# Cross-attention and LoRA feed-forward: keys ahead of the transposes of x, identity matmuls in TensorE's early waits, new orders of loads and queues

## The chip, the cores and the metric

The kernel runs on the 8 cores of one Trainium2 chip. Each core gets two of the 16 batch entries and does the whole computation for them; no core waits for another. The metric is device microseconds of the slowest core, as the median of several runs. TensorE's clock has two levels, 1.2 and 2.4 GHz; the profile's "clock" or PEclk is the granted share of the full one.

## The reference

```python
def xattn(x, context, mask, Wq, Wkv, Wo, bo):      # 16 heads of 64, x and context 256 x 256
    q = x @ Wq
    k, v = jnp.split(context @ Wkv, 2, axis=-1)
    sim = jnp.einsum('bhid,bhjd->bhij', q, k) * SCALE
    sim = jnp.where(mask, sim, max_neg)
    sim = jnp.clip(sim, -5.0, 5.0)
    attn = softmax(sim)
    return (attn @ v) @ Wo + bo                    # heads merged
def ffn(x):                                        # base and LoRA of the top-1 of 8 experts
    top1 = argmax(softmax(x @ gate_W.T + gate_b))
    base = x @ wi_W.T + wi_b
    inter = relu(base + (x @ lora_A[top1].T) @ lora_B[top1].T)
    return inter @ wo_W.T + wo_b
x = x + tanh(g_xattn) * xattn(layernorm(x), ctx, mask, ...)
x = x + tanh(g_ffn) * ffn(layernorm(x))
```

## The kernel before

Every fp32 product is made of three matmuls of rounded parts: each operand is split into a rounded "hi" and the remainder "lo", and hi·hi, hi·lo and lo·hi are summed in PSUM. ScalarE makes the hi part (`hi:wk 0.1` is the hi part of piece 1 of Wk, `k 0.1` the evacuation of a product), VectorE or GpSimd the remainder (`lo:wk 0.1`). A step `name b.k` belongs to batch entry b and piece k.

The steps are: `ctx` (context loaded, split), `x_stats`, `x_rstd`, `x_norm` (layernorm of x), `xT` (four 128x128 transposes on TensorE against an identity), `q`, `k` (four pieces of 12 matmuls each), `v` (four pieces of 6 matmuls of 512 columns), `scores` (8 head pairs), `clip` (VectorE), `probs` (two Exp on ScalarE, then the remainder on GpSimd, or half of it on VectorE where VECTOR_ORDER names it), `apply` (12 matmuls into `o_ps`), `den` and `norm` (division by the sums), `o`, `wo`, then the feed-forward part: `x2...`, `gateT`, `gate`, `choose`, `downT`, `up`, `add_lora`, `y`.

Each engine walks through a list of such steps written out by hand: TENSOR_ORDER, SCALAR_ORDER, VECTOR_ORDER, GPSIMD_ORDER, and SYNC_ORDER for the loads, which all go through one queue. An engine does its steps strictly in this order and waits on semaphores where a step needs another engine's result, so a step that waits holds everything behind it. `q`, `k`, `v` and `xT` take turns in the two PSUM banks `g_ps`, in TensorE's order; a bank is free again when the remainder of its last product has been made (`FREES`, line 294). Matmuls on `s_ps` are scores, on `o_ps` apply. TensorE begins with WARM_UP = 11 matmuls of the identity with itself (line 610); the trace has two records for each of them.

Of the kernel before, what the change touches and what calls it, by code (L numbers as in the profile page):

```python
# [13 lines left out]

TENSOR_ORDER = (
# [9 lines left out]

SCALAR_ORDER = (
# [9 lines left out]

VECTOR_ORDER = (
# [10 lines left out]

GPSIMD_ORDER = (
# [5 lines left out]

SYNC_ORDER = (
# [4 lines left out]


def in_order(text):

    steps = []
    for entry in text.split(","):
        what, at = entry.split()
        b, k = at.split(".")
        steps.append((what, int(b), int(k)))
    return steps  # L70


def gated_cross_attention_and_lora_ffn(nc, x, ctxT, small, Wq, Wk, Wv, Wo, gateA, wiT, woT, lora_rows, out):
# [25 lines left out]
    TENSOR, SCALAR, VECTOR, GPSIMD, SYNC = [  # L99
        in_order(text) for text in (TENSOR_ORDER, SCALAR_ORDER, VECTOR_ORDER, GPSIMD_ORDER, SYNC_ORDER)]  # L100
# [3 lines left out]
    with ExitStack() as ctx:  # L104
        def sb(name, shape, dt=F32):
            return ctx.enter_context(nc.sbuf_tensor(name, shape, dt))
# [11 lines left out]
        wq = pair_of("wq", [128, KC, INNER])  # L118
        wk = pair_of("wk", [128, KC, INNER])
        wv = pair_of("wv", [128, KC, INNER])  # L120
        wo = pair_of("wo", [128, NP, D])
        wi = pair_of("wi", [128, KC, F])
        wf = pair_of("wf", [128, FC, D])
# [4 lines left out]
        ident = sb("ident", [128, 128])  # L128
# [15 lines left out]
        xT = pair_of("xT", [128, KC, T])  # L144
# [13 lines left out]
        v = pair_of("v", [128, JC, NP, 3, DH])  # L158
# [5 lines left out]
        probs = sb("probs_hi_part", [128, 2, 2, JC, T], F32R), probs_lo_part  # L164
# [5 lines left out]
        x2 = [sb("x2", [128, IT, D]), x_in]  # L170
        x2n = [sb("x2n", [128, IT, D]), c_in]
        x2T = [pair_of("x2T", [128, KC, T]), xT]
        gateT = [t[0:GA, 0, 0:T] for t in x2n]
# [11 lines left out]
        downT = sb("downT", [128, T], F32R)  # L185
# [3 lines left out]
        o_ps = [ctx.enter_context(nc.psum_tensor(f"o_ps{i}", [128, 2, T], F32)) for i in range(2)]  # L189
# [130 lines left out]
        def bank(what, b, k):  # L320
            return bank_of[what, b, k][0]
# [269 lines left out]
        def _(pe):  # L591
# [18 lines left out]
                pe.matmul(g_ps[0][:, 0:128], ident[:, :], ident[:, :], start=True, stop=True)  # L610
            for what, b, k in TENSOR:
                ps = bank(what, b, k) if (what, b, k) in bank_of else None
                if what != "apply":
                    wait_bank(pe, what, b, k)
                if what == "scores":
# [5 lines left out]
                    for j in range(JC):  # L621
                        keys = slice(128 * j, 128 * j + 128)
                        for n, (kp, qp) in enumerate([(0, 0), (0, 1), (1, 0)]):
                            for h, rows in enumerate(HEAD_ROWS):
                                last = pe.matmul(s_ps[a][:, h, j, :], kT[kp][rows, slot, a, keys],  # L625
                                                 qT[qp][rows, slot, a, :], start=j == 0 and n == 0,
                                                 stop=j == JC - 1 and n == 2)
# [90 lines left out]
                elif what == "add_lora":  # L718
# [4 lines left out]
                    for a in range(2):  # L723
                        last = pe.matmul(bank("up", b, k)[:, T * a:T * a + T],
                                         lora_w[:, 128 * (2 * k + a):128 * (2 * k + a) + 128], downT[:, :],
                                         start=False, stop=a == 1)
# [261 lines left out]
```

## Time and profile before

| | us |
|---|---|
| median of 3 runs | 139.94 (139.86 to 140.71) |
| the profiled execution | 141.3 |
| its span, slowest core (core 1) | 139.5 |
| its other spans | 136.5 to 138.5 |

Engines of core 1, busy of the span: PE 89%, VectorE 72%, ScalarE 61%, GpSimd 55%. DMA moves 9.39 MB, most of it in the first 20 us and 0.52 MB out at the end. The profiled execution's time is 1.8 us more than the span of its slowest core; the span runs from that core's first to its last instruction.

How to read the rows further below: a timeline row has its start, its length, the engine and line, what is written from what, and in brackets how long the engine stood idle before it and what ended that. A window row has the stretch and its length, then the busy time of the engines with the number of instructions. Lengths of ScalarE and matmul rows overlap with the next row a little, so the price of a row is best read from start to start.

### The profile page before, as it was taken

What the parts mean: (1) busy time and instruction counts of PE and PEld (TensorE: products, weight loads), DVE (VectorE), ACT (ScalarE), POOL (GpSimd) and SP (SyncE); (2) the same over time, 40 slices, a digit from 0 to 9 for tenths busy, and PEclk for the clock granted to TensorE, in tenths of its full rate; (3) what the DMA queues carried; (4) which work ended last, traced back from release to release, by engine and by line L of the source; (5) the groups of instructions that cost most, each with busy time, mean ns of one, the idle gap of its engine ahead of it and who ended that gap; (6) DMA issues with size and microseconds to landing.
All of it is one profiled execution on the core that took longest, in us unless ns stands there. A gap on an engine that the chain in (4) does not pass through costs nothing.

```text
span 139.5 us, 2637 instructions; the slowest of 8 cores (136.5 to 139.5 us)
## 1 busy us (share of the span) xinstructions
PE 124.8 (89%) x990; PEld 114.8 (82%) x990; DVE 100.7 (72%) x210; ACT 85.0 (61%) x135; POOL 76.2 (55%) x64
## 2 busy tenths in 40 slices
PE   5834998999999998999999999696959999989992
PEld 5834986798899997989999998495949998979991
DVE  0542499976899999898899998987798467341711
ACT  3137285949978999988966975769693510111600
POOL 3413455564399676899849885967982301300000
PEclk9995599999999999999999999999999999999999
DMA  4769992152900000000005200000000000110011
GB/s 136 177 202 359 337 278 108 33 193 19 362 2 0 2 0 5 0 0 0 5 9 219 75 5 0 0 0 5 2 0 0 0 5 0 38 38 0 5 38 38
DMA packets 4332, 9.39 MB, mean 67 GB/s; under 512 B 608, under 2 KB 1120, under 8 KB 4320
## 3 DMA queue, kind: packets, MB, share of 16 engines
q1 hardware_dynamic: 4320, 9.22, 20.6%
q8 instruction: 8, 0.13, 0.4%
q14 instruction: 4, 0.03, 0.1%
HBM read 8.70 MB, written 0.52 MB: 66 GB/s over the span
## 4 chain that ended last, share of the span: by engine, by line
PE 57%; POOL 12%; DVE 10%; DMA 7%; ACT 6%; issue 6%; SPq 1%; ACTq 0%; DVEq 0%; POOLq 0%
PE g_ps L594 10%; PE g_ps L596 9%; PE g_ps L595 9%; DMA w_buf<-in_Wq 7%; PE s_ps L625 6%; POOL probs_lo_part L483 5%; PE o_ps L594 5%; PE o_ps L595 4%; PE o_ps L596 4%; PE s_ps L594 3%; PE s_ps L596 3%; PE s_ps L595 3%; DVE exp_s L852 2%; POOL oT_lo L464 2%; POOL wi_lo L458 2%
## 5 line engine op out<-in xcount | busy, mean ns | idle before, releaser
L483 POOL TENSOR_TENSOR probs_lo_part<-exp_s,probs_hi_part 128x1024 fp32r<-128x1024 f32 (+1 forms) x16 | 37.7, 2361 | 14.0 <-ACT exp_s L523 14.0
L594 PE MATMUL o_ps<-probs_hi_part,v_hi 128*128 128x256 f32 x64 | 19.2, 300 | 3.2 <-POOL probs_lo_part L483 2.5
L852 DVE SCALAR_TENSOR_TENSOR exp_s<-s_ps,bound 128x1024 f32<-128x1024 f32 x16 | 19.5, 1221 | 3.1 <-PE s_ps L625 1.6
L522 ACT ACTIVATE probs_hi_part<-exp_s 128x1024 fp32r<-128x1024 f32 x16 | 16.9, 1056 | 2.6 <-DVE exp_s L852 2.5
L595 PE MATMUL o_ps<-probs_lo_part,v_hi 128*128 128x256 f32 x64 | 18.1, 282 | 0.0
L596 PE MATMUL o_ps<-probs_hi_part,v_lo 128*128 128x256 f32 x64 | 18.0, 282 | 0.0
L523 ACT ACTIVATE exp_s<-exp_s 128x1024 f32<-128x1024 f32 x16 | 16.7, 1046 | 0.0
L594 PEld LDWEIGHTS o_ps<-probs_hi_part,v_hi 128*128 128x128 f32 x64 | 12.1, 189 | 4.9 <-POOL probs_lo_part L483 3.1
L464 POOL TENSOR_TENSOR oT_lo<-o_raw,oT_hi 128x512 fp32r<-128x512 f32 x8 | 10.4, 1302 | 6.5 <-ACT oT_hi L507 6.5
L595 PEld LDWEIGHTS o_ps<-probs_lo_part,v_hi 128*128 128x128 f32 x64 | 12.2, 190 | 0.0
L596 PEld LDWEIGHTS o_ps<-probs_hi_part,v_lo 128*128 128x128 f32 x64 | 12.2, 190 | 0.0
L594 PE MATMUL g_ps<-xT_hi,wq_hi 128*128 128x256 f32 x32 | 9.9, 310 | 2.4 <-POOL wq_lo L458 1.8
L625 PE MATMUL s_ps<-qT_hi,kT_hi 64*128 64x256 f32 x64 | 10.7, 321 | 0.0
L594 PE MATMUL g_ps<-cT_hi,wk_hi 128*128 128x256 f32 x32 | 9.7, 303 | 1.2 <-DVE wk_lo L742 1.1
L594 PEld LDWEIGHTS g_ps<-xT_hi,wq_hi 128*128 128x128 f32 x32 | 6.5, 204 | 3.7 <-DVE xT_lo L742 2.1
L595 PE MATMUL g_ps<-xT_lo,wq_hi 128*128 128x256 f32 x32 | 9.5, 297 | 0.0
L596 PE MATMUL g_ps<-xT_hi,wq_lo 128*128 128x256 f32 x32 | 9.5, 296 | 0.0
L625 PE MATMUL s_ps<-qT_lo,kT_hi 64*128 64x256 f32 x64 | 9.4, 280 | 0.0
L596 PE MATMUL g_ps<-cT_hi,wk_lo 128*128 128x256 f32 x32 | 9.3, 292 | 0.0
L625 PE MATMUL s_ps<-qT_hi,kT_lo 64*128 64x256 f32 x64 | 9.3, 278 | 0.0
L594 PE MATMUL g_ps<-wf_hi,inter_hi 128*128 128x256 f32 x32 | 9.2, 289 | 0.0
L595 PE MATMUL g_ps<-cT_lo,wk_hi 128*128 128x256 f32 x32 | 9.3, 290 | 0.0
(174 smaller groups left out, 408.4 us busy)
## 6 DMA issues: line engine op xcount, KB each, us to landing
w_buf<-in_Wk SPq DMA_DIRECT2D x4, 256.0 KB, 9.0
w_buf<-in_Wv SPq DMA_DIRECT2D x2, 512.0 KB, 8.8
w_buf<-in_Wq SPq DMA_DIRECT2D x4, 256.0 KB, 9.2
w_buf<-in_Wo SPq DMA_DIRECT2D x2, 512.0 KB, 10.0
w_buf<-in_woT SPq DMA_DIRECT2D x2, 512.0 KB, 4.3
w_buf<-in_wiT SPq DMA_DIRECT2D x2, 512.0 KB, 3.9
x_in<-in_x SPq DMA_DIRECT2D x3, 256.0 KB, 2.9
c_in<-in_ctxT SPq DMA_DIRECT2D x2, 256.0 KB, 3.2
```

What stands on the lines that cost most here:

```text
L458: pool.tensor_tensor(w[1], buf, as_f32(w[0]), ALU.subtract).then_inc(split[name][k], 1)
L464: pool.tensor_tensor(oT[1][:, 2 * k:2 * k + 2, :], o_raw[:, s:s + 2, :], as_f32(oT[0][:, 2 * k:2 * k + 2, :]), ALU.subtract).then_inc(o_lo, 1)
L483: pool.tensor_tensor(lo, exp_s[:, k % 2, heads, :, :], as_f32(hi), ALU.subtract) \
L522: act.activation(probs[0][:, k % 2, :, :, :], c, ACT.Exp, scale=SCALE)
L523: act.activation(c, c, ACT.Exp, scale=SCALE).then_inc(exp_done, 1)
L594: pe.matmul(out_, cut_l(lhs[0]), cut_r(rhs[0]), start=start, stop=False)
L595: pe.matmul(out_, cut_l(lhs[0]), cut_r(rhs[1]), start=False, stop=False)
L596: return pe.matmul(out_, cut_l(lhs[1]), cut_r(rhs[0]), start=False, stop=stop)
L625: last = pe.matmul(s_ps[a][:, h, j, :], kT[kp][rows, slot, a, keys], qT[qp][rows, slot, a, :], start=j == 0 and n == 0, stop=j == JC - 1 a ...
L852: last = dve.scalar_tensor_tensor(exp_s[:, k % 2, :, :, :].rearrange("p h j t -> p (h j) t"), s_ps[k % 2][:, :, :, :].rearrange("p h j t - ...
```

## The change

There are 7 new steps `fill` on TensorE, each of two more identity matmuls into the bank `o_ps[1]`, which apply 0.1 is the first to use. They wait for nothing. Three stand between the warm-up and k 0.0, two behind k 0.0, one behind xT 0.0 and one ahead of apply 0.1. k 0.0 goes ahead of xT 0.0 and k 0.1 ahead of q 0.0. The five orders are rewritten. Of the remainders, ctx 0.0 goes from GpSimd to VectorE, `wk` 0.0, `wq` 0.1 and `wq` 0.3 from VectorE to GpSimd, `wk` 0.1 from GpSimd to VectorE, and half of probs 0.5 to VectorE. The diff of the lists is cut to their first rows.

```diff
 TENSOR_ORDER = (
-    "xT 0.0, k 0.0, q 0.0, v 0.0, k 0.1, scores 0.0, v 0.1, q 0.1, scores 0.1, v 0.2, q 0.2, k 0.2, apply 0.0, "
+    "fill 0.0, fill 0.1, fill 0.2, k 0.0, fill 0.3, fill 0.4, xT 0.0, fill 0.5, k 0.1, q 0.0, v 0.0, scores 0.0, "
+    "v 0.1, scores 0.1, q 0.1, v 0.2, q 0.2, k 0.2, apply 0.0, v 0.3, scores 0.2, scores 0.3, k 0.3, fill 0.6, "
...
 SCALAR_ORDER = (
-    "ctx 0.0, hi:wk 0.0, hi:wv 0.0, hi:wq 0.0, xT 0.0, k 0.0, hi:wk 0.1, q 0.0, hi:wv 0.1, hi:wk 0.2, v 0.0, "
+    "ctx 0.0, hi:wk 0.0, hi:wk 0.1, hi:wq 0.0, k 0.0, xT 0.0, hi:wv 0.0, k 0.1, hi:wv 0.1, q 0.0, hi:wq 0.1, "
...
 VECTOR_ORDER = (
-    "x_stats 0.0, x_stats 0.1, x_norm 0.0, lo:wk 0.0, xT 0.0, lo:wv 0.0, k 0.0, q 0.0, lo:wv 0.1, v 0.0, "
-    "lo:wq 0.1, bounds 0.0, k 0.1, clip 0.0, v 0.1, lo:wk 0.3, x_stats 1.0, q 0.1, clip 0.1, v 0.2, x_stats 1.1, "
+    "ctx 0.0, x_stats 0.0, x_stats 0.1, x_norm 0.0, lo:wk 0.1, k 0.0, xT 0.0, lo:wv 0.0, k 0.1, q 0.0, "
+    "bounds 0.0, lo:wv 0.1, clip 0.0, v 0.0, v 0.1, lo:gate 0.0, x_stats 1.0, q 0.1, v 0.2, clip 0.1, "
...
 GPSIMD_ORDER = (
-    "x_rstd 0.0, ctx 0.0, lo:wq 0.0, lo:wk 0.1, lo:wk 0.2, ones 0.0, lo:wq 0.2, probs 0.0, x_rstd 1.0, "
+    "lo:wk 0.0, x_rstd 0.0, lo:wq 0.0, ones 0.0, lo:wq 0.1, lo:wk 0.2, lo:wq 0.2, probs 0.0, lo:wq 0.3, "
...
 SYNC_ORDER = (
-    "ctx 0.0, x 0.0, w:wk 0.0, w:wv 0.0, w:wq 0.0, w:wv 0.1, w:wk 0.1, w:wk 0.2, w:gate 0.0, w:wq 0.1, "
+    "ctx 0.0, w:wk 0.0, x 0.0, w:wq 0.0, w:wk 0.1, w:wv 0.0, w:wv 0.1, w:wk 0.2, smalls 0.0, w:wq 0.1, "
...
             for what, b, k in TENSOR:
                 ps = bank(what, b, k) if (what, b, k) in bank_of else None
+                if what == "fill":
+
+                    assert TENSOR.index((what, b, k)) < TENSOR.index(("apply", 0, 1))
+                    for _ in range(2):
+                        pe.matmul(o_ps[1][:, 0, 0:128], ident[:, :], ident[:, :], start=True, stop=True)
+                    continue
                 if what != "apply":
```

The load queue (SP), its first issues before:

```order
L397 DMA c_in<-in_ctxT 128x512
L393 DMA x_in<-in_x 128x512
L419 DMA w_buf<-in_Wk 128x512
L419 DMA w_buf<-in_Wv 128x1024
L419 DMA w_buf<-in_Wq 128x512
L419 DMA w_buf<-in_Wv 128x1024
L419 DMA w_buf<-in_Wk 128x512 x2
```

and in the change:

```order
L396 DMA c_in<-in_ctxT 128x512
L418 DMA w_buf<-in_Wk 128x512
L392 DMA x_in<-in_x 128x512
L418 DMA w_buf<-in_Wq 128x512
L418 DMA w_buf<-in_Wk 128x512
L418 DMA w_buf<-in_Wv 128x1024 x2
L418 DMA w_buf<-in_Wk 128x512
```

Wk piece 0 moved from third to second place and x from second to third; Wq piece 0 moved from fifth to fourth, Wk piece 1 from seventh to fifth, both ahead of Wv.

ScalarE from the start before:

```order
L507 ACTIVATE cT_hi<-c_in 128x512
L507 ACTIVATE wk_hi<-w_buf 128x2x256
L507 ACTIVATE wv_hi<-w_buf 128x2x512
L507 ACTIVATE wq_hi<-w_buf 128x2x256
L507 ACTIVATE xT_hi<-g_ps 128x512
L507 ACTIVATE kT_hi<-g_ps 128x512
L507 ACTIVATE wk_hi<-w_buf 128x2x256
L507 ACTIVATE qT_hi<-g_ps 128x512
```

and in the change:

```order
L506 ACTIVATE cT_hi<-c_in 128x512
L506 ACTIVATE wk_hi<-w_buf 128x2x256 x2
L506 ACTIVATE wq_hi<-w_buf 128x2x256
L506 ACTIVATE kT_hi<-g_ps 128x512
L506 ACTIVATE xT_hi<-g_ps 128x512
L506 ACTIVATE wv_hi<-w_buf 128x2x512
L506 ACTIVATE kT_hi<-g_ps 128x512
L506 ACTIVATE wv_hi<-w_buf 128x2x512
L506 ACTIVATE qT_hi<-g_ps 128x512
```

The hi part of Wk piece 1 moved ahead of the evacuation of k 0.0 (`kT_hi`), and that ahead of the evacuation of xT; the hi part of Wv moved behind both.

## Rows read from the trace of the kernel before

**Rows 1.** Spans and mean granted TensorE clock of cores 1, 6 and 7.

```profile
core 1: 139.5 us, clock 0.976
...
core 6: 138.5 us, clock 1.000
core 7: 136.5 us, clock 0.987
```

**Rows 2.** TensorE timeline: first `o_ps` record (apply 0.0) of cores 1, 6, 7.

```profile
30.39 0.28 PE L594 MATMUL o_ps<-probs_hi_part,v_hi 128*128 128x256 f32 x1
...
29.38 0.28 PE L594 MATMUL o_ps<-probs_hi_part,v_hi 128*128 128x256 f32 x1
...
27.38 0.28 PE L594 MATMUL o_ps<-probs_hi_part,v_hi 128*128 128x256 f32 x1
```

**Rows 3.** Windows, core 1: busy of PE, PEld, DVE, ACT, POOL; PE clock, DMA share, GB/s.

```profile
30.00:80.00 50.00, 49.52 (x429) 45.94 (x428) 44.22 (x83) 44.11 (x69) 38.17 (x20) 1.00 0.15 49
80.00:109.00 29.00, 24.66 (x211) 22.45 (x210) 25.39 (x64) 19.65 (x33) 21.03 (x13) 1.00 0.01 2
```

**Rows 4.** TensorE timeline, core 1: start, length, instruction, [idle before it].

```profile
1.53 5.06 PE L610 MATMUL g_ps<-ident 128*128 128x128 f32 x22 [1.53 <-POOL ident L432]
7.97 0.66 PE L602 MATMUL g_ps<-ident,x_in 128*128 128x128 f32 x4 [1.38 <-DVE x_in L760]
...
13.93 0.55 PE L594 MATMUL g_ps<-xT_hi,wq_hi 128*128 128x256 f32 x1 [1.82 <-POOL wq_lo L458]
...
16.63 0.63 PE L594 MATMUL g_ps<-wv_hi,cT_hi 128*128 128x512 f32 x1
...
31.82 0.40 PE L594 MATMUL g_ps<-wv_hi,cT_hi 128*128 128x512 f32 x1
...
33.30 0.39 PE L625 MATMUL s_ps<-qT_hi,kT_hi 64*128 64x256 f32 x2
...
34.21 0.39 PE L594 MATMUL g_ps<-cT_hi,wk_hi 128*128 128x256 f32 x1
...
35.80 0.39 PE L625 MATMUL s_ps<-qT_hi,kT_hi 64*128 64x256 f32 x2
```

**Rows 5.** Window of core 1 in the slow stretch, same columns as Rows 3.

```profile
13.50:17.00 3.50, 3.07 (x13) 3.06 (x14) 1.97 (x3) 0.77 (x2) 2.00 (x2) 0.50 1.06 347
```

**Rows 6.** ScalarE timeline, core 1.

```profile
8.23 0.63 ACT L507 ACTIVATE wk_hi<-w_buf 128x512 fp32r<-128x512 f32 x1 [4.14 <-DMA w_buf<-in_Wk]
9.89 1.06 ACT L507 ACTIVATE wv_hi<-w_buf 128x1024 fp32r<-128x1024 f32 x1 [1.03 <-DMA w_buf<-in_Wv]
...
12.35 0.58 ACT L507 ACTIVATE xT_hi<-g_ps 128x512 fp32r<-128x512 f32 x1
...
13.59 0.63 ACT L507 ACTIVATE wk_hi<-w_buf 128x512 fp32r<-128x512 f32 x1 [0.17 <-DMA w_buf<-in_Wk]
```

**Rows 7.** VectorE timeline, core 1.

```profile
4.13 0.75 DVE L746 BATCH_NORM_STATS2 stats<-x_in 128x6 f32<-128x256 f32 x2 [4.13 <-DMA x_in<-in_x]
...
6.26 1.66 DVE L760 TENSOR_SCALAR x_in<-x_in,moments,rstd 128x256 f32<-128x256 f32 x2 [0.82 <-POOL rstd L451]
8.89 0.69 DVE L742 TENSOR_TENSOR wk_lo<-w_buf,wk_hi 128x512 fp32r<-128x512 f32 x1 [0.98 <-ACT wk_hi L507]
```

**Rows 8.** Core 0's first `wk_hi` (ScalarE) and core 7's first `stats` (VectorE).

```profile
6.24 0.63 ACT L507 ACTIVATE wk_hi<-w_buf 128x512 fp32r<-128x512 f32 x1 [1.62 <-DMA w_buf<-in_Wk]
...
4.94 0.75 DVE L746 BATCH_NORM_STATS2 stats<-x_in 128x6 f32<-128x256 f32 x2 [4.94 <-DMA x_in<-in_x]
```

**Rows 9.** TensorE timeline, core 1: two waits later in the program.

```profile
54.68 0.39 PE L594 MATMUL o_ps<-probs_hi_part,v_hi 128*128 128x256 f32 x1 [0.48 <-POOL probs_lo_part L483]
...
89.84 0.28 PE L594 MATMUL g_ps<-x2T_hi,gate_w_hi 128*40 128x256 f32 x1 [1.32 <-DVE x2T_lo L742]
```

**Rows 10.** GpSimd timeline, core 1: a whole and a half remainder of probabilities.

```profile
52.23 2.39 POOL L483 TENSOR_TENSOR probs_lo_part<-exp_s,probs_hi_part 128x1024 fp32r<-128x1024 f32 x1 [0.42 <-ACT exp_s L523]
...
102.59 1.79 POOL L483 TENSOR_TENSOR probs_lo_part<-exp_s,probs_hi_part 128x512 fp32r<-128x512 f32 x1 [0.56 <-ACT exp_s L523]
```

60 rows, old and new, of tables (GPSIMD_ORDER, SCALAR_ORDER, SYNC_ORDER, TENSOR_ORDER) are left out of this document.

## The prediction

> **What bounds the kernel now.** I read the cores' spans first, then the start of TensorE's timeline on several cores, then the windows. The question is whether a late start is given back later. It is not. Each core's first `o_ps` matmul (apply 0.0) starts at 30.39, 29.38 and 27.38 us on cores 1, 6 and 7 [rows 2], and their spans are 139.5, 138.5 and 136.5 us [rows 1]. The differences are 109.11, 109.12 and 109.12 us. So everything from apply 0.0 to the end is one rigid block of 109.1 us, and the cores differ only in when it begins. In that block TensorE is busy 49.52 of the 50 us from 30 to 80, then 24.66 of 29, where VectorE is at 25.39 [rows 3]. What can be won cheaply lies ahead of apply 0.0, and a microsecond won there should arrive whole at the end.
>
> Ahead of it core 1 loses time in two ways. It waits: 1.38 us for normalised x, 1.82 us for `wq_lo` [rows 4]. And its granted clock falls to 0.50, the lower of the two levels (1.2 of 2.4 GHz) [rows 5]: q 0.0, twelve matmuls, takes 16.63 - 13.93 = 2.70 us [rows 4], where k 0.3, twelve of the same shape, takes 35.80 - 34.21 = 1.59 us at full clock. Before the fall TensorE had done its warm-up, four transposes of 0.66 us in all and little else. Core 6 shows a mean clock of 1.000 [rows 1] yet starts apply 0.0 two us after core 7, so the recorded clock alone does not order the cores. Landings matter as much: the third transfer (Wk piece 0) lands at 8.23 us on core 1 and the fourth (512 KB of Wv) at 9.89 [rows 6], while on core 0 the third lands at 6.24 [rows 8].
>
> **The change, part by part.** The work up to apply 0.0 is the same set of units before and after: xT, three of k, three of q, three of v, two scores. Only order, engine and landings change.
>
> *Loads.* Wk piece 0 takes second place, x third. The second transfer landed at 4.13 (core 1 [rows 7]) to 4.94 us (core 7 [rows 8]), the third at 6.24 to 8.23. So `wk_lo` 0.0, now on GpSimd, is ready at 4.13 + 0.63 + 1.2 = 6.0 us at the earliest (half of a 2.39 us whole [rows 10]) and 4.94 + 0.63 + 1.79 = 7.4 at the latest (the half that ran beside a VectorE subtraction). Keys no longer wait for x. But x lands about 4 us later, and its chain of statistics and normalisation took 6.26 + 1.66 - 4.13 = 3.79 us [rows 7]. On a core like core 1 x is normalised at 8.23 + 3.79 = 12.0 us, not 7.9.
>
> *Fills ahead.* Eleven warm-up matmuls took 5.06 us, 0.46 each, and end at 6.6 us [rows 4]. Six more follow (fill 0.0 to 0.2). None ran at full clock in this trace. Bounds: 0.46 each, and 0.33 each from the transposes (two records of 0.66/4). They end at 8.6 to 9.4 us, k 0.0 (1.59) at 10.2 to 11.0, and fills 0.3 and 0.4 at 11.5 to 12.8. The lower bound is nearer, since the transposes stand just behind the warm-up; then the fills are over before x is ready at 12.0 and cost nothing on the slowest core. At the upper bound they cost 0.8 us. On a core where x lands at 6.24 their cover is gone and they cost up to 1.5 us, but such a core does not set the time.
>
> *k 0.1 and q 0.0.* VectorE does `lo:wk` 0.1 (0.69), then the remainder of k 0.0 (0.69), which frees k 0.1's bank: 12.0 + 1.4 = 13.4 us. TensorE meanwhile does xT (0.66) and fill 0.5 (0.66), also 13.4. Behind it stand ScalarE's `xT_hi` (0.58) and VectorE's remainder (0.69), ready at about 14.0, under k 0.1. q 0.0 then has `wq_lo` waiting, since Wq piece 0 is fourth in the queue now, no later than 9.89.
>
> *On to apply 0.0.* From k 0.1 on, TensorE has five units of k or q (1.59), three of v (33.30 - 31.82 = 1.48) and two scores (34.21 - 33.30 = 0.91): 7.95 + 4.44 + 1.82 = 14.2 us [rows 4]. I add no stall: I followed ScalarE and VectorE through their new orders with these durations, and each bank was free when its turn came, by 0.3 us at the closest (scores 0.0 on q's remainder, q 0.2 on q 0.1's). Apply 0.0 starts at 13.4 + 14.2 = 27.6 us against 30.39: **2.8 us earlier** on core 1. x landing at the ends of the known spread, 6.24 and (as a fourth transfer) 9.89 us, makes it 25.6 to 29.3.
>
> *The block behind it.* Fill 0.6 puts two matmuls (0.66 us, at most 0.92) ahead of apply 0.1 where TensorE has no idle time. Against it, apply 0.5 waits 0.48 us for GpSimd [rows 9], and half of probs 0.5 goes to VectorE: GpSimd's part falls from 2.39 to at most 1.79 us [rows 10]. VectorE pays 0.69 for that in a stretch where it is nearly full. scores 1.6 (0.91 us) moves into the 1.32 us wait ahead of gateT 0.0 [rows 9], but apply 1.5 after it hangs on VectorE's norm 1.3 and then ScalarE and GpSimd, whose sums do not change, so I count nothing. 0.66 - 0.48 = **+0.2 us**. Bounds: -1.3 (that wait gone whole) to +1.3 (0.66 + 0.69, no slack used). The late loads (Wk piece 3, Wf piece 1) go behind others; their readers stand behind q 0.2 on ScalarE, which by the sum above comes after 23 us, and the queue's DMA share is already down to 0.15 from 30 us on [rows 3]. Nothing.
>
> **Sum.** 139.5 - 2.8 + 0.2 = 136.9 us of span. The profiled execution took 141.3 us, 1.8 more than its span, and the runs' median is 139.94; so the slowest core of an ordinary run begins its block about 1.4 us sooner than core 1 here, at 29.0. Taken as a difference the change gives 139.94 - 2.6 = 137.3 us. Taken as it stands, with a slowest core whose x lands near 7.7 us instead of 8.23, block start 27.1, it gives 27.1 + 109.1 + 0.2 + 1.8 = 138.2. I choose between them, nearer to the first, since the slow clock, which the change also takes away, is part of what made ordinary runs' slowest core slow: **137.7 us**.
>
> **A rule against it.** What the rows show is four transposes between idle stretches ahead of the fall of the clock [rows 4, 5]. The Trainium skill, "TensorE: Matmul & The Clock Gate", section on the PE-mode transpose, says that transposes do not count as busy for the clock in the way matmuls do. By it the new stretch of a wait, xT and one fill ahead of k 0.1 could still lose the full clock; the first rival prices that case from rows.
>
> **Rivals.** (1) *The clock falls all the same.* k 0.1 and q 0.0 then run at the lower level, 2.70 - 1.59 = 1.1 us more each: 137.7 + 2.2 = 139.9 us. For it: xT still comes with 0.5 to 1 us of wait around it. Against: warm-up, fills and k 0.0 now run nearly unbroken to 11.5 us, where before TensorE stood idle or transposed from 6.6 to 9.7. Chance 0.10.
> (2) *The block grows.* VectorE, 25.39 of 29 us busy from 80 to 109 [rows 3], gets probs 0.5 and the whole program less time ahead; its 0.69 us and the fill come through uncovered: +1.3 instead of +0.2, 138.8 us. Chance 0.12.
> (3) *The other side: ScalarE stands behind Wk piece 1.* Its new order has `hi:wk` 0.1 and `hi:wq` 0.0 ahead of the evacuations of k 0.0 and xT. If piece 1 lands at W, the bank is freed at W + 0.63 + 0.6 + 0.6 + 0.69 = W + 2.5, and apply 0.0 starts at W + 16.7. As seventh transfer it was there at 13.59 us [rows 6]; at the same time now, apply 0.0 would start at 30.3, no gain. It decides from 13.7 us on; at 15.4 us the block starts 1.7 us later than before and the time is 141.8. Against it: 1 MB of Wv now stands behind it, and a transfer with 1.25 MB up to its end landed at 9.89. For it: transfers issued together share the engines, and Wv follows directly. Chance 0.08.
> (4) *The edit does nothing*: x, now behind Wk, makes the slow core exactly as late as before (x landing beyond 9.89, the block from 29.3 on): 1.1 - 0.2 us less than the profiled one, 139.0 us, up to 140.5. Chance 0.07.
>
> **Chances and range.** My forecast has 0.62. One per cent, about what can be told from no change here, is 138.5 and 141.3 us. Most of my forecast (0.56) and part of rival 2 (0.06) lie below 138.5: faster 0.62. Rivals 1 and 4, the rest of 2 and the forecast's tail: within 0.27. Rival 3 and a joint failure of clock and block (0.03): slower 0.11. The range runs from 135.6 (x at 6.24 us to 7.2 on every core, 3.8 us or more of the 30.39 gone, the block a little better) to 139.9 us (rivals 1 and 2 and most of 4).
>
> **What the changed profile would show.** k 0.0 starting at 7.5 to 9.4 us, ahead of the transposes; x landing at 6.2 to 8.3; PEclk at 9 or more in all early slices; q 0.0 lasting about 1.6 us; apply 0.0 on the slowest core between 26.5 and 28; span minus apply 0.0 of 109.1 to 109.6 us on every core. Wrong would be a clock row of 0.50, ScalarE idle before `wk_hi` past 12 us, or a block longer than 110.

## The result, and the profile after

| | before | changed |
|---|---|---|
| median us | 140.32 (139.86 to 140.78, 4 runs) | 142.74 (142.03 to 143.63, 4 runs) |
| profiled execution, us | 141.3 | 142.83 |
| spans of the cores, us | 136.5 to 139.5 | 138.1 to 141.0 |
| apply 0.0 starts, by core | 27.38 to 30.39 | 25.80 to 27.51 |
| apply 0.0 to the end, by core | 109.05 to 109.15 | 112.27 to 113.60 |

The changed kernel is **slower**, by 1.8%: ratio 1.0176, 95% interval 1.0103 to 1.0248. I had forecast 137.7 us. Ratios, here and below, take only executions within 1.5% of their kernel's fastest in which neither half of the chip ran over 1% longer than the other at a lower clock.

The start did what was forecast. The spans of the changed kernel's cores 3 and 4, with their clock:

```profile
core 3: 138.1 us, clock 1.000
core 4: 141.0 us, clock 0.988
```

and their first `o_ps` matmuls from the probabilities (TensorE timeline: start, length), core 3 first:

```profile
25.80 0.28 PE L593 MATMUL o_ps<-probs_hi_part,v_hi 128*128 128x256 f32 x1
...
27.51 0.28 PE L593 MATMUL o_ps<-probs_hi_part,v_hi 128*128 128x256 f32 x1
```

The slowest core begins apply 0.0 at 27.51 us, against 30.39 in [rows 2]. But 138.1 - 25.80 is 112.3, and 141.0 - 27.51 is 113.5, where [rows 1, 2] gave 109.1 on every core. Cores 1, 3 and 7, whose mean clock stays at 1.000, have 112.3; the five at 0.986 to 0.988 have 113.5 to 113.6. So the block lost 3.2 us on all cores and 1.25 more on those whose clock fell.

TensorE's timeline of core 4 shows the waits in it (in brackets the idle time and what ended it):

```profile
53.79 0.58 PE L593 MATMUL o_ps<-probs_hi_part,v_hi 128*128 128x256 f32 x1 [2.17 <-DVE probs_lo_part L747]
...
93.16 0.38 PE L593 MATMUL o_ps<-probs_hi_part,v_hi 128*128 128x256 f32 x1 [0.68 <-POOL probs_lo_part L482]
...
96.08 0.41 PE L711 MATMUL g_ps<-ident,down_s 128*128 128x128 f32 x2 [1.24 <-DVE down_s L747]
```

The first row answers to the 0.48 us of [rows 9]: apply 0.5 now waits 2.17 us, and no longer for GpSimd but for VectorE's half of probs 0.5. GpSimd's timeline and then VectorE's around it, core 4:

```profile
50.81 2.37 POOL L457 TENSOR_TENSOR wi_lo<-w_buf,wi_hi 128x1024 fp32r<-128x1024 f32 x1
...
50.98 2.75 DVE L747 TENSOR_TENSOR probs_lo_part<-exp_s,probs_hi_part 128x512 fp32r<-128x512 f32 x1
53.76 0.69 DVE L747 TENSOR_TENSOR v_lo<-g_ps,v_hi 128x512 fp32r<-128x512 f32 x1
```

VectorE's half takes 2.75 us. A subtraction of the same 128x512 shape takes 0.69 [rows 7]. GpSimd had begun `wi_lo` 0.17 us earlier, and VectorE's operation ends 0.55 us after `wi_lo` does (50.98 + 2.75 = 53.73; 50.81 + 2.37 = 53.18). And behind the wait the clock falls to the lower level, 0.50, for a while. Windows of core 4 (columns as in [rows 3], the clock third from the right):

```profile
50.00:53.00 3.00, 1.62 (x12) 1.41 (x12) 2.92 (x4) 2.68 (x5) 3.00 (x2) 1.00 0.00 0
53.00:56.00 3.00, 2.21 (x10) 2.22 (x11) 2.97 (x4) 0.38 (x1) 0.19 (x1) 0.64 0.00 0
56.00:60.00 4.00, 4.00 (x41) 3.73 (x39) 3.25 (x7) 3.11 (x6) 2.30 (x1) 0.85 0.00 0
```

Before it fell, TensorE had been busy 1.62 of 3 us. The dip is over by 58 us. Only the five cores that have such a dip carry the 1.25 us; cores 1, 3 and 7 waited 2.16 to 2.18 us at the same place and kept their clock.

### The profile page after: what moved, and what is told of

The parts are those of the page before. It is cut to its first block, busy times and chain, and to the rows that moved or that the text cites. A ratio compares the mean times of both kernels' runs of the same rounds, so it can differ in the third digit from the quotient of the medians.

```text
span 141.0 us, 2695 instructions; the slowest of 8 cores (138.1 to 141.0 us)
## 1 busy us (share of the span) xinstructions
PE 126.5 (90%) x1018; PEld 117.1 (83%) x1018; DVE 103.3 (73%) x210; ACT 85.3 (61%) x135; POOL 76.7 (54%) x65
## 4 chain that ended last, share of the span: by engine, by line
PE 42%; DVE 30%; POOL 10%; issue 9%; DMA 4%; ACT 3%; SPq 1%; DVEq 0%; POOLq 0%
PE g_ps L593 8%; PE g_ps L594 7%; PE g_ps L595 7%; DVE exp_s L857 6%; POOL probs_lo_part L482 5%; DMA x_in<-in_x 4%; PE o_ps L593 3%; PE s_ps L593 3%; PE s_ps L594 3%; PE s_ps L595 3%; DVE o_raw L781 3%; DVE o_raw L785 2%; PE o_ps L595 2%; PE o_ps L594 2%; DVE den_T L777 2%
## 5 line engine op out<-in xcount | busy, mean ns | idle before, releaser
L482 POOL TENSOR_TENSOR probs_lo_part<-exp_s,probs_hi_part 128x1024 fp32r<-128x1024 f32 (+1 forms) x16 | 36.6, 2292 | 16.2 <-ACT exp_s L522 16.2
L593 PEld LDWEIGHTS o_ps<-probs_hi_part,v_hi 128*128 128x128 f32 x64 | 12.6, 197 | 7.2 <-POOL probs_lo_part L482 3.6
L594 PE MATMUL o_ps<-probs_lo_part,v_hi 128*128 128x256 f32 x64 | 18.6, 290 | 0.0
L595 PE MATMUL o_ps<-probs_hi_part,v_lo 128*128 128x256 f32 x64 | 18.6, 290 | 0.0
L522 ACT ACTIVATE exp_s<-exp_s 128x1024 f32<-128x1024 f32 x16 | 16.7, 1045 | 0.0
L594 PEld LDWEIGHTS o_ps<-probs_lo_part,v_hi 128*128 128x128 f32 x64 | 12.7, 199 | 0.0
L595 PEld LDWEIGHTS o_ps<-probs_hi_part,v_lo 128*128 128x128 f32 x64 | 12.7, 199 | 0.0
L528 ACT ACTIVATE o_raw<-o_ps 64x256 f32<-64x256 f32 x16 | 6.1, 381 | 7.5 <-PE o_ps L595 5.9
L630 PE MATMUL s_ps<-qT_hi,kT_hi 64*128 64x256 f32 x64 | 10.2, 314 | 0.3 <-DVE exp_s L857 0.3
L594 PE MATMUL g_ps<-wf_lo,inter_hi 128*128 128x256 f32 x32 | 9.0, 283 | 0.0
L595 PE MATMUL g_ps<-wf_hi,inter_lo 128*128 128x256 f32 x32 | 9.0, 282 | 0.0
```

The costliest lines, as they stand in the source:

```text
L482: pool.tensor_tensor(lo, exp_s[:, k % 2, heads, :, :], as_f32(hi), ALU.subtract) \
L522: act.activation(c, c, ACT.Exp, scale=SCALE).then_inc(exp_done, 1)
L528: act.activation(o_raw[0:64, slot, :], o_ps[k % 2][64:128, 0, :], ACT.Copy)
L593: pe.matmul(out_, cut_l(lhs[0]), cut_r(rhs[0]), start=start, stop=False)
L594: pe.matmul(out_, cut_l(lhs[0]), cut_r(rhs[1]), start=False, stop=False)
L595: return pe.matmul(out_, cut_l(lhs[1]), cut_r(rhs[0]), start=False, stop=stop)
```

## The experiments

Blocks below run from a core's first `o_ps` matmul of apply 0.0 to the end of its span, in the profiled execution; as long as the clock stays up they repeat within 0.25 us from core to core, in most kernels within 0.15. That makes them sharper than the times, which hang on when each load lands. Ratios are given where they were timed beside the kernel before. The letters of theories and rivals are those of the expectation quoted just above.

### The half back on GpSimd

```diff
 VECTOR_ORDER:  ..., norm 0.2, norm 0.3,
-  probs 0.5,
   v 1.0, clip 0.6, ...
```

> The changed kernel with probs 0.5 whole on GpSimd again (VectorE's half gone); all else as changed. Theory A (VectorE's half of probs 0.5 stood still beside GpSimd's `wi_lo`, 2.75 us instead of 0.69, and the 2.17 us TensorE then waited also cost it its full clock): the wait ahead of apply 0.5 falls to 0.5 us or less, no slice after 20 us shows a lower clock, and the block from apply 0.0 to the end falls from 113.5 to about 110.6 us; ratio to the kernel before about 0.985 to 0.995. Rival B (the block grew by fill 0.6 and by the new order of its tail): the wait goes but the block stays at 112 us or more, ratio 1.00 or above.

Measured: blocks of 110.24 to 110.38 us on all eight cores, clocks of 0.999 to 1.000, slowest span 137.1 us. Core 4: its span, its apply 0.0, and the wait ahead of apply 0.5:

```profile
core 4: 136.7 us, clock 1.000
...
26.46 0.28 PE L595 MATMUL o_ps<-probs_hi_part,v_hi 128*128 128x256 f32 x1
...
50.99 0.39 PE L595 MATMUL o_ps<-probs_hi_part,v_hi 128*128 128x256 f32 x1 [0.40 <-POOL probs_lo_part L484]
```

The half on VectorE and what hung on it is 112.3 - 110.25 = 2.05 us without the clock and 3.3 with it. Theory A's price for the block (110.6) was right and rival B's (112) wrong. The forecast ratio stayed untested: this kernel's four executions ranged from 138.9 to 143.75 us, too far apart for one, and in three of them one or two cores ended at 140.3 to 141.9 us (more on this below). 1.1 us over 109.1 remain.

### The half in the kernel before

```diff
 VECTOR_ORDER (kernel before):  ..., norm 0.2, norm 0.3,
+  probs 0.5,
   v 1.0, clip 0.6, ...
```

> The kernel before with half of probs 0.5 given to VectorE, at the same place of its list (behind norm 0.3). There GpSimd stands idle when VectorE comes to its half (53.5 us; GpSimd's half ends at about 53.5). Theory A: no collision, the half takes 0.7 us, apply 0.5 starts no later than before (54.68 less up to 0.4), ratio 1.00 within 0.5%. Rival C (VectorE has no room for the half, wherever GpSimd is): clip 0.6 and what follows come 0.6 us or more later, ratio 1.005 or more.

Measured: ratio 0.9999 (0.9968 to 1.0031), blocks 109.07 to 109.19 us. VectorE's half on core 2:

```profile
51.80 0.69 DVE L743 TENSOR_TENSOR probs_lo_part<-exp_s,probs_hi_part 128x512 fp32r<-128x512 f32 x1
```

So VectorE has room for the half: no loss, but no gain either. Rival C falls. The wait ahead of apply 0.5 vanished and the end did not move.

### One wait more on GpSimd

```diff
                 if what.startswith("lo:"):
                     ...
                     pool.wait_ge(rounded[name][k], 1)
+                    if (name, k) == ("wi", 0):
+                        pool.wait_ge(probs_lo, 1)
```

> The changed kernel with one wait more: GpSimd's `lo:wi` 0.0 waits until VectorE has made its half of probs 0.5. Work and its place on each engine are as changed. Theory A: VectorE's half takes about 0.7 us instead of 2.75, TensorE's wait ahead of apply 0.5 falls from 2.17 to under 0.5 us, the later clock dip is gone, and the ratio comes to that of the kernel with probs 0.5 on GpSimd within 0.5% (about 0.985 to 0.995). Rival C (the half is too much for VectorE): VectorE's half is short but the block stays above 112 us.

Measured: ratio 0.9933 (0.9885 to 0.9981), blocks 110.14 to 110.24 us, clocks 0.998 to 1.000. VectorE's half and then GpSimd's `wi_lo`, core 4:

```profile
49.03 0.69 DVE L749 TENSOR_TENSOR probs_lo_part<-exp_s,probs_hi_part 128x512 fp32r<-128x512 f32 x1
...
49.87 2.41 POOL L459 TENSOR_TENSOR wi_lo<-w_buf,wi_hi 128x1024 fp32r<-128x1024 f32 x1 [0.95 <-DVE probs_lo_part L749]
```

With every operation in its place and a wait *added*, the block loses 2.1 us and the clock stays up. This run alone settles that the two operations side by side were the cause of those 2.1 us, and that the fall of the clock came behind their wait. The ratio rests on four of ten executions. In two others four or two cores ran at a clock of 0.83, and in four others single cores ended at 139.3 to 141.8 us, so the median of all ten is 141.67 us, against 140.64 before.

### Two attempts to make it happen in the kernel before

```diff
 VECTOR_ORDER (kernel before): ..., norm 0.3,
+  probs 0.5,
   v 1.0, ...
 SCALAR_ORDER: hi:lora 0.1,
+  hi:wi 0.0,        (taken from behind v 1.0)
 GPSIMD_ORDER: probs 0.5,
+  lo:wi 0.0,        (taken from behind o 0.1)
   o 0.1, ...
```

> The kernel before with half of probs 0.5 on VectorE (as in the second experiment, whose block was 109.1 us) and with `hi:wi` 0.0 and `lo:wi` 0.0 moved forward as in the change, so that GpSimd begins its 2.4 us remainder of Wi just when VectorE comes to its half. Theory A (while GpSimd is in such an operation VectorE's subtraction of two SBUF operands stands still until it ends): VectorE's half ends about 0.55 us after `wi_lo`, taking 2 us or more, TensorE waits 1.5 to 2.2 us ahead of apply 0.5, and the block grows from 109.1 to 110.7 or more, to 112 where the clock falls after it. Rival C (it was something else in the changed lists): a half of 0.7 us and a block within 0.3 us of 109.1.

Measured: blocks 109.46 to 109.62 us, a half of 0.70 us. That is rival C's forecast for the half, and its bound of 0.3 us for the block was passed by 0.2 us. VectorE, then GpSimd, core 3:

```profile
53.06 0.70 DVE L743 TENSOR_TENSOR probs_lo_part<-exp_s,probs_hi_part 128x512 fp32r<-128x512 f32 x1
...
53.17 2.85 POOL L459 TENSOR_TENSOR wi_lo<-w_buf,wi_hi 128x1024 fp32r<-128x1024 f32 x1
```

The miss was instructive. VectorE began 0.11 us *before* GpSimd here, and it was GpSimd's operation that grew, from 2.4 to 2.85 us. Moving the half one step back puts it the other way round:

```diff
 VECTOR_ORDER: ..., norm 0.3,
-  probs 0.5,
   v 1.0,
+  probs 0.5,
   clip 0.6, ...
```

> As the kernel before with the half and the early Wi, but VectorE comes to its half one step later, behind v 1.0: about 0.6 to 1 us after GpSimd has begun `wi_lo`, where in that run it had begun 0.11 us ahead of it (0.70 us for the half, 2.85 instead of 2.4 for `wi_lo`). Theory A': whichever of the two begins first holds the other until it is done. The half then begins inside `wi_lo`, takes 2 us or so and ends 0.5 to 0.6 us after it; TensorE waits about 2 us more ahead of apply 0.5 and the block is 111.5 us or more, up to 113 where the clock falls. If the half takes 0.7 to 1.2 us there, the standing still in the changed kernel has another cause.

Measured on core 4, the one whose block was disturbed least (111.55 us, clock 0.988; the others 112.8 to 114.4 at 0.952 to 0.986): GpSimd, VectorE, TensorE.

```profile
51.80 2.35 POOL L459 TENSOR_TENSOR wi_lo<-w_buf,wi_hi 128x1024 fp32r<-128x1024 f32 x1
...
52.60 2.10 DVE L743 TENSOR_TENSOR probs_lo_part<-exp_s,probs_hi_part 128x512 fp32r<-128x512 f32 x1
...
54.75 0.39 PE L595 MATMUL o_ps<-probs_hi_part,v_hi 128*128 128x256 f32 x1 [2.86 <-DVE probs_lo_part L743]
```

The half begins 0.8 us after `wi_lo`, takes 2.10 us and ends 0.55 us after it (52.60 + 2.10 = 54.70; 51.80 + 2.35 = 54.15), to the hundredth as in the changed kernel. Mechanism and price are now shown in the other kernel: 111.55 us of block on this core against 109.62 in the run before, +1.9 us for one step's place. Theory A', whoever begins first holds the other, stands for this place; in the changed kernel 0.17 us decided.

It does not hold everywhere. In the changed kernel's start, GpSimd and then VectorE on core 1:

```profile
10.12 2.04 POOL L457 TENSOR_TENSOR wq_lo<-w_buf,wq_hi 128x512 fp32r<-128x512 f32 x1 [0.47 <-ACT wq_hi L506]
...
10.34 0.69 DVE L747 TENSOR_TENSOR wk_lo<-w_buf,wk_hi 128x512 fp32r<-128x512 f32 x1
```

GpSimd's row begins 0.22 us ahead, and still it was GpSimd that took longer, 2.04 us instead of 1.27. It had begun while VectorE was in the normalisations of x, which stand just before. On core 4 the same pair, 0.18 us apart, went the other way (1.39 us on GpSimd, 1.76 on VectorE). Over all traces kept here, 119 VectorE subtractions of this shape from two SBUF operands begin inside a longer one of GpSimd: 107 end 0.54 to 0.56 us after it, and the other 12, all at this place of the new start, take 0.68 to 0.69.

### Fill 0.6 and the new tail

```diff
 the changed kernel, probs 0.5 on GpSimd:
 TENSOR_ORDER: scores 0.3, k 0.3,
-  fill 0.6,
   apply 0.1, ...
```

> The changed kernel with probs 0.5 whole on GpSimd (block 110.25 us) and now also without fill 0.6. If fill 0.6 is paid in full (two matmuls where TensorE is never idle), the block falls by 0.5 to 0.6 us to about 109.7; if later waits take it up, it stays at 110.2. What is then left over 109.1 belongs to the new order of the tail.

Measured: blocks 110.26 to 110.35 us. The second case: in this order the fill costs nothing that can be seen. Next, still without the fill, the old lists for the second half as well:

```diff
 TENSOR_ORDER, behind k 1.2 (and the other engines' lists likewise):
-  scores 1.2, scores 1.3, k 1.3, apply 1.0, q 1.3, ... scores 1.4, scores 1.5, apply 1.3, ...
+  scores 1.2, scores 1.3, k 1.3, q 1.3, apply 1.0, ... scores 1.4, apply 1.3, scores 1.5, ...
```

> As the kernel without fill 0.6 and with probs 0.5 on GpSimd, and in addition the lists of the kernel before from the second entry's k 1.2 on (TensorE), probs 1.0 (ScalarE), k 1.2 (VectorE) and probs 1.1 (GpSimd). If the rest of the growth lies in the tail's new order (TensorE waits 1.24 us for `down_s` and 0.70 for apply 1.4 there, but no longer 1.32 for x2T), the block is 109.1 to 109.2; if it lies in the middle, it stays at 109.6.

Measured: blocks 109.45 to 109.68 us, so the tail's new order costs 0.8 us and 0.4 us lie in the middle. TensorE's wait for `down_s` on core 3 with the new tail:

```profile
91.43 0.41 PE L713 MATMUL g_ps<-ident,down_s 128*128 128x128 f32 x2 [1.22 <-DVE down_s L749]
```

and with the old one, where the wait ahead of gateT is back and this one is small:

```profile
85.36 0.28 PE L595 MATMUL g_ps<-x2T_hi,gate_w_hi 128*40 128x256 f32 x1 [1.33 <-DVE x2T_lo L749]
...
90.26 0.41 PE L713 MATMUL g_ps<-ident,down_s 128*128 128x128 f32 x2 [0.36 <-DVE down_s L749]
```

The new tail filled the 1.33 us ahead of gateT with scores 1.6. It paid 0.68 us in a new wait ahead of apply 1.4, 0.86 more ahead of the `down_s` transposes and 0.18 more ahead of the next apply. These waits account for 0.4 of the 0.8 us; where the rest lies was not traced. The place where TensorE waited was not what set the end.

```diff
 the new start with the old rest (below):
 TENSOR_ORDER: scores 0.2, k 0.3,
+  fill 0.6,
   scores 0.3, apply 0.1, ...
```

> The new start with the old rest (block 109.15 us) and fill 0.6 put back behind k 0.3. If the fill costs its own length, the block is 109.7; if the 0.49 us wait ahead of apply 0.5 takes it up, 109.2 to 109.3.

Measured: blocks 109.52 to 109.60 us against 109.15, so 0.4 us, between the two cases. On core 3 TensorE's start of k 0.3 and of scores 0.3 are 2.04 us apart with the fill and 1.60 without, so the fill is 0.44 us long, not 0.66, and in the old middle it is paid whole.

### The new start with the old rest

```diff
 each engine's list: the changed kernel's up to apply 0.0 (TensorE), k 0.2 (ScalarE),
 x_norm 1.0 (VectorE), x_rstd 1.0 (GpSimd), all of SYNC_ORDER; from there the kernel before's
```

> The new lists up to apply 0.0 (TensorE), k 0.2 (ScalarE), x_norm 1.0 (VectorE), x_rstd 1.0 (GpSimd) and all loads as changed, and from there the lists of the kernel before, with neither fill 0.6 nor the half of probs 0.5 on VectorE. If the start is worth what the traces show (apply 0.0 at 25.8 to 27.5 us instead of 27.4 to 30.4) and the old block keeps its 109.1 us: slowest span about 136.5, ratio 0.975 to 0.985. If an earlier start is itself what lengthens the block (VectorE or the loads behind): a block of 110.5 us or more, ratio 0.99 or above.

Measured: ratio 0.9843 (0.9752 to 0.9934), blocks 109.09 to 109.22 us. Core 4's span and its apply 0.0:

```profile
core 4: 135.1 us, clock 1.000
...
26.01 0.28 PE L596 MATMUL o_ps<-probs_hi_part,v_hi 128*128 128x256 f32 x1
```

Beginning earlier does not by itself lengthen the block. The ratio rests on two of four executions here. Timed again beside the next two on a chip where the kernel before took 143.47 us, and then on one where it took 140.5:

> The new start with the old rest once more, timed in five rounds beside the next two: ratio to the kernel before 0.975 to 0.99; apply 0.0 at 25.5 to 28 us on the cores, with no clock fall. It is the candidate for a version that is faster than both.

> The new start with the old rest, on another chip: ratio to the kernel before 0.975 to 0.99; blocks of 109.1 us where the clock stays up.

Measured: on the first chip medians of 141.61 against 143.47 us, no interval; on the other **0.9857 (0.9822 to 0.9892)**, median 138.72 against 140.5. This version is faster than the kernel before, and by the two ratios than the changed one. One thing speaks against it: in some executions a core or two come late. In the traces of two of them one core began its block at 30.75 or 31.44 us. GpSimd's and then VectorE's timeline on the core of 31.44 (it is in the run with fill 0.6 in the old middle):

```profile
10.70 1.26 POOL L460 TENSOR_TENSOR wq_lo<-w_buf,wq_hi 128x512 fp32r<-128x512 f32 x1 [0.37 <-ACT wq_hi L509]
...
12.01 0.96 POOL L478 MEMSET v_hi<- 128x1024 f32 x1
12.90 0.96 POOL L479 MEMSET v_lo<- 128x1024 f32 x1
...
8.25 0.75 DVE L754 BATCH_NORM_STATS2 stats<-x_in 128x6 f32<-128x256 f32 x2 [3.20 <-DMA x_in<-in_x]
...
10.36 3.64 DVE L768 TENSOR_SCALAR x_in<-x_in,moments,rstd 128x256 f32<-128x256 f32 x2 [0.81 <-POOL rstd L453]
```

x's two normalisations took 3.64 us, where the two take 0.74 otherwise: again VectorE stood still beside GpSimd, here through the remainder of Wq begun 0.34 us after them and on through two memsets, to 0.14 us past the end of the last (14.00 against 13.86). In the other trace GpSimd began 0.03 us after them; wherever it began 0.42 us or more after them they took 0.74, so it is most likely the second of the two that is caught. Untraced executions suggest how often: on the chip of the first experiments, nine of the sixteen executions of kernels with the new start in which no core's clock fell below 0.95 have a core that ended at 138.8 to 141.9 us, while the others mostly ended at 135 to 138; on the last chip it is one of seven. That these are the same event was not traced.

### The fills

```diff
 the new start with the old rest:
 TENSOR_ORDER:
-  fill 0.0, fill 0.1, fill 0.2,
   k 0.0,
-  fill 0.3, fill 0.4,
   xT 0.0,
-  fill 0.5,
   k 0.1, ...
```

> The same without any fill. If the fills are what keeps the clock up (theory D), the granted clock falls to the lower level after 8 us on some or all cores, k 0.1 and q 0.0 take 2.7 us there instead of 1.6, and apply 0.0 starts up to 2 us later: ratio 0.99 or above. If keys ahead of x are enough by themselves (rival), the clock stays up, k 0.0 starts up to 0.8 us earlier, and the ratio is that of the kernel with fills within 0.3%.

> The same without fills. Theory D (the fills keep the clock up): a stretch at 0.50 after 10 us on most cores, k 0.1 and q 0.0 taking together 4 to 5.5 us instead of 3.1, apply 0.0 about 1 us later than with fills, and a ratio about 0.7 to 1% above that of the kernel with fills. Rival: the same ratio within 0.3%.

Measured: medians of 142.95 us against 141.61 with fills and 143.47 before on the first chip; on the other chip ratio 0.9926 (0.9887 to 0.9964) against 0.9857 with them. Windows of core 3 without fills:

```profile
5.00:8.00 3.00, 1.65 (x15) 1.49 (x14) 1.60 (x7) 0.56 (x1) 1.51 (x2) 1.00 0.94 309
8.00:11.00 3.00, 1.35 (x10) 0.91 (x9) 1.44 (x4) 1.69 (x4) 0.91 (x2) 1.00 1.01 274
11.00:14.00 3.00, 2.27 (x10) 2.27 (x11) 2.50 (x3) 1.50 (x2) 2.71 (x5) 0.57 0.97 313
```

and with them:

```profile
5.00:8.00 3.00, 3.00 (x28) 3.00 (x27) 0.48 (x1) 0.28 (x1) 1.26 (x1) 1.00 0.79 214
8.00:11.00 3.00, 1.35 (x13) 1.16 (x11) 2.07 (x9) 1.58 (x3) 1.06 (x2) 1.00 1.06 319
11.00:14.00 3.00, 2.90 (x23) 2.71 (x24) 2.57 (x4) 1.74 (x4) 3.00 (x5) 1.00 0.93 262
```

Without fills TensorE was busy 1.65 of the 3 us from 5 to 8 and 1.35 of the next 3, and then the clock fell to 0.50 in k 0.1; with them it had been busy 3.00 and 1.35 and kept it. The clock fell so on four of the eight cores of this trace, not on most of them as expected, and there k 0.1 and q 0.0 together took 4.3 to 4.5 us; with fills it fell on none ahead of 17 us, and the two took 3.1. So the fills keep the clock up at this place, as theory D says. Their worth is about 0.7% or 1 us, half of the start's gain, but the two intervals overlap by a little, so this size is not sharp.

```diff
 the kernel before:
 TENSOR_ORDER:
+  fill 0.0, fill 0.1,
   xT 0.0,
+  fill 0.2,
   k 0.0,
+  fill 0.3, fill 0.4,
   q 0.0, ...
```

> The kernel before with fills in its own waits: two steps ahead of xT 0.0, one ahead of k 0.0, two ahead of q 0.0, all orders else as before. Theory D: no clock fall, q 0.0 takes 1.6 us on every core, apply 0.0 starts up to 1.2 us earlier on the slow cores (at 27.4 to 29.2), ratio about 0.993. Rival: fills only stand in the way (up to 0.9 us ahead of k 0.0), ratio 1.00 or above.

Measured: median 142.90 against 143.47 us, apply 0.0 at 27.99 to 29.69 us. The direction is theory D's, but 0.4% without an interval is inconclusive.

### The loads

```diff
 SYNC_ORDER, in the new start with the old rest:
-  ctx 0.0, w:wk 0.0, x 0.0, w:wq 0.0, w:wk 0.1, w:wv 0.0, w:wv 0.1, w:wk 0.2, ...
+  ctx 0.0, x 0.0, w:wk 0.0, w:wv 0.0, w:wq 0.0, w:wv 0.1, w:wk 0.1, w:wk 0.2, ...
```

> The new start with the old rest, but the loads in the order of the kernel before (x second, Wv piece 0 ahead of Wq piece 0, Wk piece 1 seventh). If the new load order carries the gain, ScalarE's `hi:wk` 0.1 waits for its piece until 12.3 to 13.6 us with xT's evacuation behind it, and apply 0.0 starts at 28.5 us or later, ratio 0.995 or above. If order on the engines carries it, apply 0.0 stays at 26 to 27.5.

Measured: median 145.93 against 143.47 us, the slowest of that batch by far, and apply 0.0 at 29.10 to 31.36 us. ScalarE, core 1:

```profile
6.30 0.63 ACT L508 ACTIVATE wk_hi<-w_buf 128x512 fp32r<-128x512 f32 x1 [0.63 <-DMA w_buf<-in_Wk]
...
12.05 0.63 ACT L508 ACTIVATE wk_hi<-w_buf 128x512 fp32r<-128x512 f32 x1 [5.12 <-DMA w_buf<-in_Wk]
```

ScalarE stood 5.12 us before Wk piece 1, and xT's evacuation behind it came at 13.59 instead of about 11.4. So the new engine orders need the new load order: with the old one they lose. What the new loads would give to the old engine orders was not run. Rival 3 of the prediction is a real mechanism where the load order does not prevent it, with a higher price: on core 1 apply 0.0 came at 30.62 us, 18.6 after piece 1 landed and not 16.7, as the granted clock also was at 0.61 from 14 to 17 us, where k 0.1 ran.

## Why the prediction was wrong

**The rigid block.** The reading was right for what it compared: 109.1 us on cores that run the same lists. I carried it over to a kernel whose lists behind apply 0.0 were rewritten, and gave the rewriting +0.2 us with bounds of -1.3 and +1.3. It was +4.4 us: 2.05 for the half standing still, 1.25 for the clock behind it, 0.8 for the tail, 0.4 for the new order of the middle, in which fill 0.6 adds nothing (the steps add to 4.5). The +0.2 was 0.66 for the fill less 0.48 for a wait; the first was 0.44 long, and the second was worth nothing.

**The step that failed** is "VectorE pays 0.69 for that". I took the half's price from a subtraction that ran alone, asked only what VectorE's operation does to GpSimd (the 1.79 us of [rows 10], where VectorE began first), and did not ask the reverse, nor what GpSimd does just then. The trace before had the reverse twice; GpSimd and VectorE, core 1:

```profile
19.01 1.81 POOL L458 TENSOR_TENSOR wk_lo<-w_buf,wk_hi 128x512 fp32r<-128x512 f32 x1 [3.00 <-ACT wk_hi L507]
...
20.19 1.18 DVE L742 TENSOR_TENSOR wq_lo<-w_buf,wq_hi 128x512 fp32r<-128x512 f32 x1
...
24.33 1.29 POOL L458 TENSOR_TENSOR wq_lo<-w_buf,wq_hi 128x512 fp32r<-128x512 f32 x1 [1.59 <-ACT wq_hi L507]
...
24.54 1.63 DVE L742 TENSOR_TENSOR wk_lo<-w_buf,wk_hi 128x512 fp32r<-128x512 f32 x1
```

19.01 + 1.81 is 20.82, and VectorE's 1.18 us row ends at 21.37; 24.33 + 1.29 is 25.62, and its 1.63 us row ends at 26.17. Both end 0.55 us after GpSimd's. What is left after the release, 0.55 of 0.69 us, is most of the operation. The two normalisations of 1.66 us in [rows 7], 0.74 elsewhere, are most likely the same, beside the remainder of context that GpSimd had begun at 6.18 us; that was not tested by itself. The order lists would have told the rest: `lo:wi` 0.0 moved up on GpSimd to directly behind probs 0.5, so it begins when GpSimd's own half is done, which is when VectorE comes to its own. The Trainium skill, "GPSIMD Engine Reference", section Specifications, says that GpSimd shares its SBUF interfaces with VectorE, with contention for VectorE instructions that read two SBUF inputs. The traces agree and give the form it takes here: not slower, but standing still until the other has ended. They also agree on the two inputs: VectorE's remainders of products, which read one operand from PSUM (`v_lo<-g_ps,v_hi`), took 0.67 to 0.69 us wherever they began inside such an operation of GpSimd.

**The clock.** I priced a fall of the clock only at the start, where fills had been put. It fell at 53 us on five cores, behind a wait that this change made. On the start itself the forecast held: no lower clock ahead of apply 0.0 on any core. The rule on transposes that I weighed, from the Trainium skill's "TensorE: Matmul & The Clock Gate", section on the PE-mode transpose, did not decide there; without fills, where k 0.1 did fall to 0.50, it would fit, and these runs do not separate it from plain idleness.

**The start.** k 0.0 began at 7.0 to 8.1 us (forecast 7.5 to 9.4, so on four cores too late), since the six fills took 1.26 to 1.75 us and not 2.0 to 2.8. That is 0.21 to 0.29 us for each, where the same matmul took 0.46 in the warm-up, although the profile before has the granted clock at 1.00 there too (1.5 to 6.6 us): in the first microseconds the recorded clock does not tell the pace. Further, x landed at 6.54 to 7.74 (6.2 to 8.3), k 0.1 and q 0.0 ran at full clock, apply 0.0 came at 27.51 on the slowest core (27.6). That last agreement is in part luck: x's chain took 2.85 us, not 3.79, most likely since context's remainder had gone from GpSimd to VectorE, and core 4, the slowest, lost about as much when VectorE's `lo:wk` 0.1 stood 1.76 us beside GpSimd.

**The waits.** The 0.48 us ahead of apply 0.5, credited against fill 0.6, were worth nothing: the run with the half in the kernel before took them away and gained nothing. That the 1.32 us ahead of gateT count for nothing was right in direction, but filling them cost 0.8 us.

**The rivals.** Rival 2 (the block grows because VectorE is too full) had the right place and the wrong mechanism: VectorE had room. Its price, 138.8 us, was 4 us short. The range ended at 139.9 because no case in it let a moved operation cost more than its own length. Two slips changed nothing: the cases' chances add to 0.99 before the joint failure and 1.02 with it, and by its own sum rival 3 sets the start from a landing at 10.9 us on (10.9 + 2.5 = 13.4), not at 13.7; the piece landed by 8.49 to 9.35.

## What to carry to other kernels

Before moving an operation between VectorE and GpSimd, put both engines' timelines side by side: here a VectorE subtraction of two SBUF operands that began while GpSimd was in a long one ended in nearly all cases only after it, and a tenth or two of a microsecond decided who waited. A block that is rigid across cores is rigid for its own lists alone. And a wait of 2 us on TensorE can cost more than 2 us, since its clock may fall behind it, so look at the granted clock wherever a wait is new.

## What the runs showed of the hardware

- VectorE's 128x512 fp32 subtraction of two SBUF operands took 0.69 us alone, 2.75 and 2.10 when GpSimd had begun a 2.35 to 2.37 us one 0.17 and 0.8 us earlier, and in the four cases shown, two of Wq's and Wk's remainders among them, the subtraction ended 0.55 us after GpSimd's, as in 107 of 119 over all traces. When VectorE began 0.11 us first it took 0.70 and GpSimd 2.85. In the other 12, just behind x's normalisations, GpSimd began 0.02 to 0.23 us ahead and took longer all the same.
- VectorE's subtraction with one operand in PSUM took 0.67 to 0.69 us also inside such a GpSimd operation.
- One wait of 2.17 us in a full stream brought the clock to 0.50 on five of eight cores and left it at 1.00 on three, with the same instructions; it cost 1.25 us where it came.
- The block behind apply 0.0 repeated within 0.25 us over the cores whose clock stayed up, in most kernels within 0.15, while the times of whole executions varied by 1 us and more. The differences between cores lie in when the block begins, and so in landings, in the clock ahead of it and in who waits for whom there.
